# Opening turn of the first attention written out: weights in pieces, contraction outermost, batch 1's preparation inside it

### Which function is being tuned?

```python
a = layer_norm(audio_kv, ln_gamma, ln_beta)
Q = heads(hidden @ Wq.T); K = heads(a @ Wk.T); V = heads(a @ Wv.T)
scores = where(mask, einsum('bhtd,bhsd->bhts', Q, K) * scale, -inf)
attn = softmax(scores, axis=-1)
out = merge(einsum('bhts,bhsd->bhtd', attn, V)) @ Wo.T
return hidden + tanh(gate) * out
```

### What was edited?

The order of the first loads becomes: batch 0's transposed tokens, batch 0's context, the vectors, Wq in 4 pieces, Wk and Wv in 2 each, the mask, Wo, then batch 1's inputs, the two scalars and the residual input X. The vectors' transpose waits for one transfer in place of three. Splits of Wq, Wk and Wv run piece by piece. Turn 0 of the first attention has a routine of its own on TensorE, ScalarE and VectorE: Q^T and K^T are built with the contraction index outermost, in four partial sums over two banks, so that a piece of the weight suffices to begin; Q^T uses banks 4 and 5, the transposes banks 0 and 1, K^T banks 2 and 3; the transposes stand within Q^T, before its last quarter. Batch 1's input split, statistics and normalising stand between the evictions of Q and those of K on VectorE. The tanh of the gate moves to turn 1.

```diff
...
-            for name, t_ in (("L0_xattn_gate", gate), ("L1_xattn_alpha", alpha)):
-                SP.dma_start(t_[:, :], d[name].rearrange("(a n) -> a n", a=1).broadcast_to([P, 1])).then_inc(*vec_in.inc())
...
             PE.transpose(banks[0][:, 0:NVEC], vec_rows[:, :], ident[0:NVEC, 0:NVEC]).then_inc(*vec_T.inc())
-            ACTE.wait_ge(*vec_T(1))
-            ACTE.activation(vectors[:, :], banks[0][:, 0:NVEC], ACT.Copy).then_inc(*vec_made.inc())
-            for engine in (PE, DVE, ACTE, POOL):
-                engine.wait_ge(*vec_made(1))
+            PE.wait_ge(*vec_made(1))
+            return vec_T, vec_made
...
+        def scalars(landed):
+            for name, t_ in (("L0_xattn_gate", gate), ("L1_xattn_alpha", alpha)):
+                SP.dma_start(t_[:, :], d[name].rearrange("(a n) -> a n", a=1).broadcast_to([P, 1])).then_inc(*landed.inc())
...
+        def fetch_pieces(to, src, done):
+            n = KC // len(done)
+            for j, landed in enumerate(done):
+                fetch(to[:, j * n:(j + 1) * n], src[j * n * P:(j + 1) * n * P, :], landed)
...
+            def chunks(self, i, j):
+                n = KC // self.pieces[i]
+                return slice(j * n, (j + 1) * n)
+            def ready(self, i, k=KC - 1):
+                return sum(self.pieces[:i]) + k * self.pieces[i] // KC + 1
+            def high(self, i, j=0):
+                at = self.chunks(i, j)
+                got = self.fetched[i][j] if self.pieces[i] > 1 else self.fetched[i]
+                ACTE.wait_ge(*got(1))
+                ACTE.activation(self.pairs[i][0][:, at], self.raws[i][:, at], ACT.Copy,
...
-            def low(self, i):
-                n = self.lo.n + 1
+            def low(self, i, j=0):
+                n, at = self.lo.n + 1, self.chunks(i, j)
                 DVE.wait_ge(*self.hi(n))
-                DVE.scalar_tensor_tensor(self.pairs[i][1], self.raws[i], self.scales.get(i, 1.0),
-                                         self.pairs[i][0].bitcast(F32), ALU.mult, ALU.subtract).then_inc(*self.lo.inc())
+                DVE.scalar_tensor_tensor(self.pairs[i][1][:, at], self.raws[i][:, at], self.scales.get(i, 1.0),
+                                         self.pairs[i][0][:, at].bitcast(F32), ALU.mult, ALU.subtract).then_inc(*self.lo.inc())
...
-                    masked(0)
                     if first:
-                        for i in range(2, 4):
-                            fetch(start.raws[i], d[ws[start.order[i]]], split.fetched[i])
-                        for b in range(B):
-                            SP.dma_start(X[b][:, :, :], tokens(d["x"], b)).then_inc(*x_in[b].inc())
+                        fetch_pieces(start.raws[1], d["L0_WkT"], split.fetched[1])
+                        fetch_pieces(start.raws[2], d["L0_WvT"], split.fetched[2])
+                        masked(0)
+                        fetch(start.raws[3], d["L0_WoT"], split.fetched[3])
+                    else:
+                        masked(0)
                     for c in TURNS:
                         p = c + 1
                         if p < B:
                             if first:
+                                start.load_other(p)
                                 SP.wait_ge(*xposed(2 * p))
                                 start.load_raw(p)
                             if p >= 2:
                                 SP.wait_ge(*start.lo_o(2 * (p - 1)))
+                            if not first:
+                                start.load_other(p)
                             masked(p)
-                            start.load_other(p)
+                            if first and c == 0:
+                                scalars(scalars_in)
+                                for b in range(B):
+                                    SP.dma_start(X[b][:, :, :], tokens(d["x"], b)).then_inc(*x_in[b].inc())
                         if c == B:
                             SP.wait_ge(*mmA(2 * B))
                             SP.wait_ge(*mmV(2 * B))
...
+                    def quarter_T(w, src, k, out, x_and_y, last):
+                        for m in range(KC):
+                            for j, (x, y) in enumerate(x_and_y):
+                                ins = PE.matmul(out[m // 2][:, m % 2 * T:(m % 2 + 1) * T], w[x][:, k, m * P:(m + 1) * P], src[y][:, k, :],
+                                                start=k == 0 and m % 2 == 0 and j == 0, stop=last and k == KC - 1 and m % 2 == 1 and j == len(x_and_y) - 1)
+                            if last and k == KC - 1 and m % 2:
+                                ins.then_inc(*last.inc())
+                    def opening():
+                        all3 = ((0, 0), (0, 1), (1, 0))
+                        for k in range(KC):
+                            PE.wait_ge(*lo_o(k // 2 + 1))
+                            PE.wait_ge(*wlo(split.ready(0, k)))
+                            if k == KC - 1:
+                                PE.wait_ge(*nrm(NT))
+                                for c2 in range(2):
+                                    xpose(raw, sb[c2], c2).then_inc(*xposed.inc())
+                            quarter_T(wO, otherp, k, fb, all3, mmO)
+                        for k in range(KC):
+                            PE.wait_ge(*lo_a(k // 2 + 1))
+                            PE.wait_ge(*wlo(split.ready(1, k)))
+                            quarter_T(wA, aTp, k, sb[2:4], all3, mmA)
+                        PE.wait_ge(*loO(2))
+                        for k in range(KC):
+                            PE.wait_ge(*wlo(split.ready(2, k)))
+                            for t in range(NT):
+                                ins = proj_N(fb[t], wv, aTp, t, k, 1, first=k == 0, last=k == KC - 1)
+                                if k == KC - 1:
+                                    ins.then_inc(*mmV.inc())
...
                                 transpose_p(c - 1, s - LAG)
-                            if 0 <= c < B:
+                            if first and c == 0:
+                                if s == 0:
+                                    opening()
+                            elif 0 <= c < B:
...
+                    def turned(c2, bank):
+                        for c in range(2):
+                            k = 2 * c2 + c
+                            ins = ACTE.activation(aT[:, k, :], bank[:, c * T:(c + 1) * T], ACT.Identity,
+                                                  scale=gamma[:, k:k + 1], bias=beta[:, k:k + 1])
+                        ins.then_inc(*ev_x.inc())
+                    def opening():
+                        for c2 in range(2):
+                            ACTE.wait_ge(*xposed(c2 + 1))
+                            turned(c2, sb[c2])
+                            ACTE.wait_ge(*ev_x(c2 + 1))
+                            ACTE.activation(chunk2(aTp[0], c2), chunk2(aT, c2), ACT.Copy).then_inc(*hi_a.inc())
+                            split.high(1, c2)
+                        for c2 in range(2):
+                            ACTE.wait_ge(*mmO(c2 + 1))
+                            evict(dO[0][0], fb[c2], c2, None, hiO)
+                        for j in range(2):
+                            split.high(2, j)
+                        start.high_other(1)
+                        for c2 in range(2):
+                            ACTE.wait_ge(*mmA(c2 + 1))
+                            evict(dA[0][0], sb[2 + c2], c2, None, hiA)
+                        split.high(3)
...
                                 copy_spread(c - 1, (s - LAG) // H)
+                            if first and c == 1 and s == 4:
+                                ACTE.wait_ge(*scalars_in(2))
+                                ACTE.activation(tg[:, :], gate[:, :], ACT.Tanh).then_inc(*ready.inc())
                             if heads and s < H:
                                 exp(c - 1, s)
                             if heads and LAG <= s < H + LAG and (s - LAG) % 2:
                                 copy_pT(c - 1, s - LAG)
-                            if 0 <= c < B:
+                            if first and c == 0:
+                                if s == 0:
+                                    opening()
+                            elif 0 <= c < B:
                                 front(c, s)
                             if c >= 2:
                                 out_part(c - 2, s)
-                            if s == 17 and c + 1 < B:
+                            if s == 17 and c + 1 < B and (c or not first):
                                 ACTE.wait_ge(*(mmO if first else mmV)(2 * (c + 1)))
                                 start.high_other(c + 1)
-                            if c == 0 and s in SPLIT_AT:
+                            if not first and c == 0 and s in SPLIT_AT:
                                 split.high(SPLIT_AT[s])
                             if c >= B:
                                 ahead.act(s + SLOTS * (c - B))
...
+                    def opening():
+                        for c2 in range(2):
```

(97 more changed lines are left out.)

### What does the profiler show before the change?

One profiled execution on the slowest core, in us unless ns is written; L12 is line 12 of the kernel. 1 busy time (PEld: TensorE's weight loads), 2 busy tenths in 40 slices (PEclk: granted clock), 3 DMA queues, 4 the chain that ended last, 5 costly groups with the idle time before them and its releaser, 6 DMA issues. The chain is left out here.

```text
span 704.1 us, 9198 instructions; the slowest of 8 cores (686.5 to 704.1 us)
## 1 busy us (share of the span) xinstructions
PE 587.5 (83%) x3481; PEld 462.6 (66%) x3481; DVE 395.0 (56%) x760; ACT 273.4 (39%) x613; POOL 175.4 (25%) x100
## 2 busy tenths in 40 slices
PE   1698979978969996999975559978989887988997
PEld 1587757757957773667641247857776666966996
DVE  2556645432455449979799774765655554156111
ACT  3428576513220221031142142534474773347221
POOL 1000037002000114856466405430100252421000
PEclk9799989999996997687856657898999867999999
DMA  6700080005500254444487208001001900040000
GB/s 188 224 13 2 1 240 0 1 1 162 190 1 1 69 124 111 119 120 123 109 167 230 91 0 269 1 10 55 1 1 55 300 5 1 1 124 11 31 1 31
DMA packets 31148, 56.04 MB, mean 80 GB/s; under 512 B 5808, under 2 KB 10528, under 8 KB 31104
## 3 DMA queue, kind: packets, MB, share of 16 engines
q1 hardware_dynamic: 29952, 54.40, 28.0%
q10 hardware_dynamic: 1152, 1.05, 0.6%
HBM read 53.35 MB, written 2.10 MB: 79 GB/s over the span
## 5 line engine op out<-in xcount | busy, mean ns | idle before, releaser
L994 POOL TENSOR_TENSOR weights_raw<-C_S,C_rT 128x1024 f32<-128x1024 f32 x31 | 66.4, 2140 | 54.5 <-DVE C_K L1467 53.2
L247 POOL TENSOR_TENSOR weights_lo<-weights_raw,weights_lo 128x2048 fp32r<-128x2048 f32 x6 | 27.5, 4576 | 128.7 <-ACT weights_lo L241 128.7
L172 PE MATMUL bank<-E_sides_lo,weights_lo 128*128 128x256 f32 x312 | 44.5, 304 | 7.5 <-DVE E_sides_lo L1740 4.4
L1051 PE MATMUL vbank<-C_mix,weights_raw 128*128 128x256 f32 x192 | 49.8, 420 | 0.0
L172 PEld LDWEIGHTS bank<-E_sides_lo,weights_lo 128*128 128x128 f32 x312 | 42.2, 210 | 9.4 <-DVE E_sides_lo L1740 5.3
L1051 PEld LDWEIGHTS vbank<-C_mix,weights_raw 128*128 128x128 f32 x192 | 40.0, 212 | 9.6 <-issue 2.9
L605 ACT ACTIVATE A_late_raw<-A_late_raw,A_smin 128x256 f32<-128x256 f32 x64 | 31.9, 501 | 29.1 <-DVE A_smin L701 28.9
L605 ACT ACTIVATE E_late_raw<-E_late_raw,E_smin 128x256 f32<-128x256 f32 x64 | 32.0, 502 | 25.8 <-DVE E_smin L701 25.7
L172 PE MATMUL bank<-A_sides_lo,weights_lo 128*128 128x256 f32 (+1 forms) x216 | 37.3, 332 | 4.3 <-DVE weights_lo L253 3.2
L1457 DVE TENSOR_TENSOR weights_raw<-weights_raw,vbank 128x1024 f32<-128x1024 f32 x32 | 38.8, 1213 | 2.6 <-DMA weights_raw<-act_vT 2.3
L701 DVE CUSTOM_DVE_ANT_0 E_late_raw<-vbank,E_late_raw 128x256 f32<-128x256 f32 x64 | 24.3, 419 | 28.0 <-PE vbank L458 28.0
(11 more groups left out here) (366 smaller groups left out, 1439.0 us busy)
## 6 DMA issues: line engine op xcount, KB each, us to landing
weights_raw<-act_vT SPq DMA_DIRECT2D x32, 512.0 KB
weights_raw<-in_L_xattn_fc_w SPq DMA_DIRECT2D x3, 1024.0 KB, 10.2
E_late_raw<-in_L_xattn_proj_w SPq DMA_DIRECT2D x2, 1024.0 KB, 11.0
Z_raw<-in_xT SPq DMA_DIRECT2D x2, 512.0 KB, 5.6
A_late_raw<-in_L_WqT SPq DMA_DIRECT2D x1, 1024.0 KB, 9.7
A_raw<-in_ctx SPq DMA_DIRECT2D x2, 512.0 KB, 6.5
A_late_raw<-in_L_WkT SPq DMA_DIRECT2D x1, 1024.0 KB, 10.7
A_late_raw<-in_L_WvT SPq DMA_DIRECT2D x1, 1024.0 KB, 16.5
```

The lines of the kernel that those rows point to most:

```text
L172: ins = PE.matmul(out, lhs[x], rhs[y], start=first and i == 0 and j == 0, stop=last and i == n - 1 and j == 2)
L247: POOL.tensor_tensor(self.pairs[i][1], self.raws[i], self.pairs[i][0].bitcast(F32), ALU.subtract).then_inc(*self.lo.inc())
L994: engine.tensor_tensor(Vk[N % NV][:, :, :].rearrange("p j (t e) -> p j t e", e=2), Sx[N % NX][:, :, :, None].broadcast_to([P, JQ, TP, 2]), ...
L1051: ins = PE.matmul(bank[:, c * T:(c + 1) * T], w[:, k, m * P:(m + 1) * P], xT[:, k, :], start=k == 0, stop=k == KC - 1)
```

### How long did it take before?

| quantity | value |
|---|---|
| time, median of 2 runs | 713.8 us (708.2 to 719.39) |
| the profiled execution's own time | 705.89 us |
| span of its slowest core | 704.1 us |
| spans of the 8 cores | 686.5 to 704.1 us |
| mean granted TensorE clock of the slowest core | 0.857 |
| TensorE busy | 587.5 us (83%) |
| VectorE busy | 395.0 us (56%) |
| ScalarE busy | 273.4 us (39%) |
| GpSimd busy | 175.4 us (25%) |

### Faster or slower?

Change in run time: -2.4%.

| | before | after |
|---|---|---|
| time, median | 716.63 us (708.2 to 722.52, 10 runs) | 696.52 us (692.07 to 715.1, 11 runs) |
| ratio, after to before | | 0.9764, 95% interval 0.9692 to 0.9837 |
| the profiled execution's own time | 705.89 us | 695.89 us |
| spans of the 8 cores | 686.5 to 704.1 us | 676.5 to 694.2 us |

The kernel became faster. The ratio is worth 16.9 us of 716.6 (11.7 to 22.1 us), more than the 9.5 us forecast; the median lies 0.5 us above the lower end of the forecast range of 696 to 712 us.

A forecast was written before the change was run, and what follows sets the result against it. The prediction took TensorE in the first 46 us to be held up by its operands' chain; Q from 11.5 us, 20.2 us of products and 2.5 us of waits end near 34 us, so 713.8 - 9.5 = 704.3 us, range 696 to 712.

The forecast's parts named there:

- Direction, and where the change acts: First 46 us: a shorter operand chain on TensorE moves everything behind it earlier; the heads keep their pace.
- The first product at 11.5 us: Start of Q: first matmul estimated at 11.5 us, from the whole of Wq being taken up at 11.06 us.
- TensorE's sum: Opening on TensorE: Q and K 6.3 us each, transposes 1.94, V 5.63, together 20.2 us, plus 2.5 us of waits.
- TensorE is through 12 us earlier: End of V's matmuls: at about 34 us in place of 46.1 us.
- VectorE gives back part: Ahead of V's copies: batch 1's statistics, its splits and Wo's 2.29 us split stand in order behind a late context transfer.
- The softmax begins at 38 us in place of 48: End of the opening: first softmax at 38 us, not 48, leaving some 9.5 us at the end.
- The size: Whole kernel: some 9.5 us gained at the end; chances 0.14 faster by over 2%, 0.83 within 2%.
- 713.8 - 9.5: Last step: the 9.5 us gain taken from a base time of 713.8 us, giving 704.3 us.
- The feared slower outcome: Batch 1's context lands late behind Wo, clock falls, heads begin as before, later stages lose 2 us: 716 us.

### Why was the prediction right, and where it was not?

The main cause of the measured gain is that Q's product starts on the first quarter of Wq. With all weights fetched and split whole and the rest of the change kept, the kernel was only 2.1 us faster than before at equal clock, which means by the offset between straight lines of core span against 1/granted clock, fitted to all executions (1.1 to 3.2 us); with Wq alone in pieces it was 8.3 us faster (7.2 to 9.7), and the full change 8.9 us (8.1 to 9.5). Q's start moved from 16.2 us (whole, in the new order of loads) to 10.5 us, medians over the cores. Wq's pieces alone are worth 6.2 of the 8.9 us.

- Direction, and where the change acts: right. The first scores start 9 us earlier (43.1 to 34.2 us, medians over the cores), and from the first softmax to the end the kernel is as long as before on cores of equal clock (638.7 and 638.8 us before, 637.6 and 638.7 us after).
- "The first product at 11.5 us": it came at 10.4 us on the slowest core, 1.1 us earlier (median of the cores 10.5). Taking Wq's whole arrival as the bound for a quarter was too careful. Cutting Wq up did not delay its last byte: ScalarE took up the last piece at 11.8 us and, in the kernel with whole weights, all of Wq at 11.8 us, medians over the cores. The Trainium skill, "DMA: Bandwidth & Descriptors", section "Anatomy of one DMA — SWDGE (gpsimd) path", puts most of a transfer's fixed cost of about 2 us into its completion; by that, four pieces in flight don't pay it four times. These transfers are issued by SyncE, so the figure is of another path, but the four pieces that ScalarE took up between 8.9 and 11.3 us on the slowest core, 2.4 us for all, agree with it.
- TensorE's sum: a start at 11.5 us, 20.2 us of products without a pause and 2.5 us of waits gave 34 us, and V ended at 34.05 us on the slowest core. That it came out so closely is luck, as its terms were off against each other: the start 1.1 us early and the 8 transposes 1.03 us instead of 1.94, but Q 6.22 + 1.67 = 7.9 us instead of 6.3, and K 7.42 instead of 6.3. Q was priced at the 0.13 us of later matmuls, though before the change its 48 had already taken 8.18 us; its first ones are slower at a granted clock of 1.00, and why is not shown. K lay in part in a stretch at the lower level, 1.2 GHz (granted 0.50 from 21 to 24 us), behind a wait of 2.3 us. On the two cores that kept a granted clock of 1.00 behind the same wait, K took 6.0 us, so the lowered clock cost the other six 1.5 us. The Trainium skill, "TensorE: Matmul & The Clock Gate", section "Wait — 56ns, not 53.3ns?", has start to start of warm matmuls, back to back, at N / 2.4 GHz plus about 2.5 ns; that would be an estimated 5.2 us for V's 24 matmuls of 512 columns, and the trace has 5.63 us, or 235 ns each. Here the trace decides.
- "TensorE is through 12 us earlier": on the slowest cores (46.1 to 34.05 us), but the slowest core before was 3 us later than the median core; in the medians it is 9 us (43.2 to 34.1 us).
- VectorE gives back part: right. The softmax starts 3.3 us after the scores in the kernel after (34.2, 37.5 us) and 1.9 us after them before (43.1, 45.0), and TensorE has a new wait of 2.0 us for V's copies.
- "The softmax begins at 38 us in place of 48": the first is right (37.5 us median, 37.3 on the slowest core), the second was the slowest core's. The median before was 45.0 us, so the start of the softmax moved by 7.5 us, not 10. The kernel still gained 8.9 us at equal clock. Where the 1.4 us between them arise was not isolated; the same 1.4 us stand between the 2.1 us gained with all weights whole and the 0.7 us by which its softmax started earlier.
- The size: 9.5 us forecast, 8.9 us at equal clock. But the time forecast was 704.3 us and the median came at 696.5 us, just inside the range of 696 to 712, and the ratio says 16.9 us (at least 11.7), or 2.4% (1.6 to 3.1%), where the prediction gave over 2% a chance of 0.14. The step that failed is the last, "713.8 - 9.5": it took one median as a fixed base. Before the change the cores' spans go from 686.5 us at clock 0.895 to 704.1 us at 0.857 in a single execution, and on a second chip the medians over all executions were 710.65 us after and 710.92 us before, while at equal clock the gain there was 9.5 us. That the median fell inside the range is thus luck too. What the first chip's ratio has over 8.9 us is not in the opening and not in the stages behind it at equal clock; that it comes from the clocks of the runs before is likely, but their clocks on that chip were recorded for one execution only, so it was not shown.

The feared slower outcome was that VectorE would stand waiting for batch 1's context with K's low part behind it. Its mechanism is real but rare and small here. In the profiled execution seven cores waited 0 to 0.9 us for the context; core 7 waited 3.4 us, its scores 1.9 us for K's low part, and its softmax started at 39.9 us, where the median was 37.5. In a second profiled execution of the same kernel the longest such wait was 1.6 us. With the preparation put back in its old order no core waited for the context and the softmax started at 36.2 us in the median, but the time was the same within what can be told (8.6 us under the kernel before).

Of the change's other parts, separate banks for the transposes gave nothing that could be told: with the transposes back in Q's banks and Wk split ahead of them the kernel was 9.4 us faster than before. The pieces of Wk and Wv gave 0.6 to 0.7 us, not told apart from nothing (intervals from about -1 to 2 us); with Wk whole the softmax started 1.1 us later, medians over the cores. The remaining 2.1 us belong to the routine, K's banks and the order of the loads together; these weren't taken apart.

### What carries over to other kernels?

Where the first product waits for a whole operand to land and to be prepared, make the contraction the outer loop and hand the operand over in slices: one slice's arrival and preparation then stand ahead of the product instead of all of it, and here that one step gave 6.2 of 8.9 us. Cut only the operand that the engine stands still for. Before moving banks or side work, look for the in-order queue that ends the stage: here it is VectorE's, which holds the same work ahead of the first softmax in every order, and two rearrangements of ScalarE's and VectorE's work changed the time by nothing that could be told. And read a change of 1% on cores of equal clock, and stage times from the median of the cores: the slowest core before was 3 us late in this stage.

### What did the runs show of the hardware?

The granted clock goes with larger differences in the time of this kernel than the change makes. On the line through all executions, a core at mean clock 0.85 takes 234 x (1/0.85 - 1/0.895) = 13.8 us longer than one at 0.895, and cores of one execution stand at either (cores 5 and 7 before at 0.855 and 0.857, cores 0 and 2 at 0.895, listed above). Most of the difference lies in late stages: before, core 0 was granted 0.89 and core 4 0.72 in the stretch from 400 to 490 us, and 0.88 and 0.78 from 490 to 600 us, while in the first 46 us both had 0.93.

A wait did not decide the clock by itself. All eight cores after the change waited 2.3 us ahead of K's 48 matmuls; six then showed 0.66 to 0.74 granted in 20 to 25 us and took 7.4 to 7.5 us for K, two stayed at 1.00 and took 6.0 us.

Cutting one transfer of 1 MB into four of 256 KB cost nothing that shows in the arrival of the last byte: the last piece and the whole were both taken up at 11.8 us, medians over the cores, in the same order of loads, and the first piece at 9.0 us.
